# Gated attention and FFN block: small steps of the maxima, means and scales moved or folded, K's ones by DMA, a new order on every engine

### What is the reference?

```python
x = x + tanh(g_xattn) * attention(layernorm(x), ctx, Wq, Wkv, Wout)   # 16 heads of 32, causal
x = x + tanh(g_ffn) * ffn(layernorm(x), w_gate, w_up, w_down, up_index, down_index)

# ffn: every product is of values rounded to fp8
scale = max(abs(x)) / GLOBAL_DIV                     # whole tensor
xr = (x / scale)[:, idx]
scale_x = max(abs(xr), axis=1) / 448                 # one per token
qx = fp8(xr / scale_x)
# weights likewise, one scale per row
g, u = qx @ qw_gate.T * scales, qx @ qw_up.T * scales
t = silu(g) * u
y = fp8(t / scale_t) @ qw_down.T * scales
```

### What does the change do?

- The three bf16 parts of the row maxima (`max_parts`, four steps of 128x32) are made by GpSimd, no longer by VectorE. They are no longer negated: K4's three extra rows hold minus one, written by two DMAs from a constant, no longer one, written by VectorE (`keys_ones`).
- The factor -1/512 of the first layernorm's mean goes into ScalarE's pass that sums (`means1`), and GpSimd's `mean1` is gone. The second layernorm's `mean2` on VectorE is gone: ScalarE's `centred` computes sum - 512 x, and the factor -512 is taken out again in `rstd2_made` and `scale_x`.
- The token scale sx of the gate products is applied by the silu, so VectorE's `gate` is a tensor_tensor instead of a scalar_tensor_tensor.
- The token scale st of the second quantisation is made by ScalarE (`scale_t`, two per sequence) instead of VectorE; its 1/448 goes into the down scale.
- The order of the steps on all five engines and the PSUM banks of nearly all steps are new, and with them which waits are needed. GpSimd's order now starts with `added`, `rstd2_made`, `max_parts`, then `up_scaled` 0 to 5 with `scales1` between, the eight `causal_part`, and `c_low` and `x_low` behind them. On ScalarE silu 0, 1 and 2 stand ahead of `maxima_taken` and `maxima_sent` (before: silu 0 and 1, then these, then silu 2). On TensorE the six gate products stand closer together, with `queries` 1 to 3 moved between other steps; `shifted` 6 and 7 follow `weighted` 0. The weight units are spread anew over the first iterations.

The diff, cut to its core. Of the loops only GpSimd's and VectorE's are shown, without the weight units, VectorE's in the new order alone.

```diff
--- before.py
+++ after.py
...
+        minus_ones = sb("minus_ones", [3 * TT * NH, P], BF16)
...
         k_bank = (bank[6], bank[7])
         q_bank = (bank[4], bank[2])
-        v_bank = (bank[2], bank[1])
-        score_pair = (pairs[2], pairs[1], pairs[0], pairs[2], pairs[0], pairs[1], pairs[0], pairs[1])
-        shifted_pair = (pairs[3], pairs[0], pairs[2], pairs[3], pairs[2], pairs[0], pairs[3], pairs[0])
-        turn_bank = bank[3]
+        v_bank = (bank[2], bank[4])
+        score_pair = (pairs[2], pairs[1], pairs[0], pairs[1], pairs[0], pairs[1], pairs[0], pairs[1])
+        shifted_pair = (pairs[3], pairs[0], pairs[3], pairs[2], pairs[0], pairs[3], pairs[0], pairs[3])
+        turn_bank = bank[0]
         weighted_bank = (bank[3], bank[6])
-        sum_bank = bank[4]
-        wo_bank = (bank[5], bank[3])
-        gate_bank = (bank[6], bank[1], bank[6], bank[0], bank[1], bank[3])
-        up_bank = (bank[4], bank[7], bank[6], bank[4], bank[3], bank[3])
+        sum_bank = bank[5]
+        wo_bank = (bank[6], bank[5])
+        gate_bank = (bank[6], bank[1], bank[2], bank[6], bank[0], bank[7])
+        up_bank = (bank[5], bank[3], bank[5], bank[5], bank[3], bank[2])
         down_bank = (bank[7], bank[5])
-        aw_bank = (4, 6, 7, 6, 0, 0, 3, 1, 6, 1)
-        w_bank = (6, 0, 2, 0, 1, 3, 7, 5, 5, 3, 0, 4, 6, 6, 7, 1)
+        aw_bank = (7, 3, 5, 4, 6, 2, 5, 3, 1, 1)
+        w_bank = (4, 6, 0, 2, 2, 2, 3, 3, 7, 0, 4, 5, 5, 0, 2, 6)
...
+            def keys_ones(i):
+                sp.wait_ge(const, N_CONST_FIRST)
+                sp.dma_start(K4[i][96:99, :, :].rearrange("r h (t s) -> r (h t) s", t=TT), minus_ones[:, :]).then_inc(k_ones[i], 16)
...
-                    pool.tensor_scalar(wscale[:, j, 0:n], wmax[:, j, 0:n], 1.0 / FP8_MAX, tanh_g[:, 1:2],
+                    pool.tensor_scalar(wscale[:, j, 0:n], wmax[:, j, 0:n], FP8_MAX**-2, tanh_g[:, 1:2],
...
-            def mean1(b):
-                pool.wait_ge(sum1_done, 2 * b + 2)
-                pool.tensor_scalar(mean_minus[:, :], sum1[:, :], -1.0 / H, None, ALU.mult).then_inc(mean1_done, 1)
...
+            def max_parts(b):
+                pool.wait_ge(max_done, 8 * b + 8)
+                m = mx[:, :, :].rearrange("p h t -> p (h t)")
+                chained(pool.tensor_copy(m_parts[:, 0, :], m))
+                chained(pool.tensor_tensor(m_rest[:, :], m, m_parts[:, 0, :], ALU.subtract))
+                chained(pool.tensor_copy(m_parts[:, 1, :], m_rest[:, :]))
+                pool.tensor_tensor(m_parts[:, 2, :], m_rest[:, :], m_parts[:, 1, :], ALU.subtract).then_inc(parts_done, 1)
...
-                chained(pool.tensor_scalar(var_eps2[:, :], var2[:, :], 1.0 / H, LN_EPS, ALU.mult, ALU.add))
+                chained(pool.tensor_scalar(var_eps2[:, :], var2[:, :], 1.0 / H**3, LN_EPS, ALU.mult, ALU.add))
...
             for k in range(-6, NB + 1):
-                at(k - 1, up_scaled, 4)
...
-                at(k - 1, up_scaled, 5)
-                at(k + 2, scales1)
-                at(k, causal_part, 0)
...
-                at(k, causal_part, 1)
...
-                at(k, causal_part, 2)
-                at(k, causal_part, 3)
...
-                at(k, causal_part, 4)
-                at(k, causal_part, 5)
-                at(k + 2, c_low)
-                at(k, causal_part, 6)
...
-                at(k, causal_part, 7)
...
-                at(k + 2, x_low, 0)
-                at(k + 2, x_low, 1)
...
-                at(k, normalised_low, 0)
...
-                at(k, normalised_low, 1)
...
+                at(k - 1, added, 0)
...
-                at(k - 1, added, 0)
-                at(k + 3, mean1)
                 at(k, rstd2_made)
...
+                at(k + 1, max_parts)
...
+                at(k - 1, added, 1)
...
                 at(k, up_scaled, 0)
                 at(k, up_scaled, 1)
...
                 at(k, up_scaled, 2)
-                at(k - 1, added, 1)
...
+                at(k + 3, scales1)
                 at(k, up_scaled, 3)
+                at(k, up_scaled, 4)
...
+                at(k, up_scaled, 5)
+                at(k + 1, causal_part, 0)
+                at(k + 1, causal_part, 1)
+                at(k + 1, causal_part, 2)
...
+                at(k + 1, causal_part, 3)
+                at(k + 1, causal_part, 4)
...
+                at(k + 1, causal_part, 5)
+                at(k + 1, causal_part, 6)
+                at(k + 1, causal_part, 7)
+                at(k + 3, c_low)
...
+                at(k + 3, x_low, 0)
+                at(k + 3, x_low, 1)
...
+                at(k + 1, normalised_low, 0)
+                at(k + 1, normalised_low, 1)
...
                     pe.wait_ge(m_stacked, 16 * b + 16)
                 if c == 0 and b:
-                    pe.wait_ge(t_done, 6 * b - 3)
+                    pe.wait_ge(gs_done, 6 * b)
                 if c == 0 and b == 0:
-                    pe.wait_ge(w_taken, 14)
-                if c == 2 and b:
+                    pe.wait_ge(k_ones[0], 16)
+                    pe.wait_ge(k_ones[1], 16)
+                    pe.wait_ge(kl_done, 2 * b + 4)
+                if c == 1 and b == 0:
+                    pe.wait_ge(aw_low, 10)
+                if c == 2:
+                    pe.wait_ge(exp_done, 8 * b + 1)
+                if c == 3 and b:
                     pe.wait_ge(t_done, 6 * b - 2)
-                if c == 3:
-                    pe.wait_ge(exp_done, 8 * b + 1)
                 if c == 4:
+                    pe.wait_ge(exp_done, 8 * b + 2)
+                if c == 5:
                     pe.wait_ge(exp_done, 8 * b + 3)
                 if c == 6:
-                    pe.wait_ge(exp_done, 8 * b + 4)
+                    pe.wait_ge(exp_done, 8 * b + 5)
                 if c == 7:
                     pe.wait_ge(exp_done, 8 * b + 6)
...
-            def sums1(b, t):
+            def means1(b, t):
                 if t == 0:
                     act.wait_ge(x_in, 16 * b + 16)
-                if t == 0 and b:
-                    act.wait_ge(xT_in, 32 * b)
-                act.activation(xcat[:, t, 0:H], xin[:, t, :], ACT.Identity, accum_out=sum1[:, t:t + 1]).then_inc(sum1_done, 1)
+                act.activation(xcat[:, t, 0:H], xin[:, t, :], ACT.Identity, scale=-1.0 / H,
+                               accum_out=mean_minus[:, t:t + 1]).then_inc(mean1_done, 1)
 
             def squares1(b, t):
-                if t == 0:
-                    act.wait_ge(mean1_done, b + 1)
+                act.wait_ge(mean1_done, 2 * b + t + 1)
                 act.activation(xcat[:, t, 0:H], xin[:, t, :], ACT.Square, bias=mean_minus[:, t:t + 1],
...
             def centred(b, t):
-                act.wait_ge(mean2_done, 2 * b + t + 1)
-                act.activation(cx[:, t, :], x1[b % 2][:, t, :], ACT.Identity, bias=mean_minus2[:, t:t + 1]).then_inc(cx_done, 1)
+                act.wait_ge(x1_done, 2 * b + t + 1)
+                act.activation(cx[:, t, :], x1[b % NX][:, t, :], ACT.Identity, bias=sum2[:, b % NX, t:t + 1],
+                               scale=-float(H)).then_inc(cx_done, 1)
 
...
             def silu(b, n):
                 act.wait_ge(gs_done, 6 * b + n + 1)
                 g = gs[:, n % 3, 0:width(n)]
-                act.activation(g, g, ACT.Silu).then_inc(silu_done, 1)
+                act.activation(g, g, ACT.Silu, scale=sx[:, chunk(n)[0]:chunk(n)[0] + 1]).then_inc(silu_done, 1)
 
...
+            def scale_t(b, t):
+                if t == 1:
+                    act.wait_ge(tmax_done, 2 * b + 2)
+                act.activation(st[:, t:t + 1], tm[:, t:t + 1], ACT.Identity, scale=sx[:, t:t + 1]).then_inc(st_done, 1)
...
-            def keys_ones(i):
-                dve.memset(K4[i][96:99, :, :], 1.0).then_inc(k_ones[i], 1)
...
-            def max_parts(b):
-                dve.wait_ge(max_done, 8 * b + 8)
-                m = mx[:, :, :].rearrange("p h t -> p (h t)")
-                chained(dve.tensor_scalar(m_parts[:, 0, :], m, -1.0, None, ALU.mult))
-                chained(dve.scalar_tensor_tensor(out=m_rest[:, :], in0=m, scalar=-1.0, in1=m_parts[:, 0, :],
-                                                 op0=ALU.mult, op1=ALU.subtract))
-                chained(dve.tensor_copy(m_parts[:, 1, :], m_rest[:, :]))
-                dve.tensor_tensor(m_parts[:, 2, :], m_rest[:, :], m_parts[:, 1, :], ALU.subtract).then_inc(parts_done, 1)
...
-                dve.scalar_tensor_tensor(out=x1[b % 2][:, t, :], in0=wo_bank[t], scalar=tanh_g[:, 0:1],
-                                         in1=x1[b % 2][:, t, :], op0=ALU.mult, op1=ALU.add,
-                                         accum_out=sum2[:, t:t + 1]).then_inc(x1_done, 1)
-
-            def mean2(b, t):
-                dve.wait_ge(x1_done, 2 * b + t + 1)
-                dve.tensor_scalar(mean_minus2[:, t:t + 1], sum2[:, t:t + 1], -1.0 / H, None, ALU.mult).then_inc(mean2_done, 1)
+                dve.scalar_tensor_tensor(out=x1[b % NX][:, t, :], in0=wo_bank[t], scalar=tanh_g[:, 0:1],
```

(180 more changed lines are left out.)

919 lines of the change are left out of this document (387 added, 532 removed).

### What did one profiled run look like?

How to read it: one execution, slowest core, us unless ns; L and a number is a source line. 1 busy time by engine, 2 the same in 40 slices (tenths; PEclk the granted TensorE clock), 3 DMA queues, 4 the chain that set the end, 5 groups by cost and what they waited for, 6 DMA issues and landing times.

```text
span 867.8 us, 16289 instructions
## 1 busy us (share of the span) xinstructions
PE 719.1 (83%) x6398; PEld 449.5 (52%) x6398; DVE 744.2 (86%) x1336; ACT 547.1 (63%) x939; POOL 463.2 (53%) x485
## 2 busy tenths in 40 slices
PE   1426777889898989898989899999989898998863
PEld 1324545556564646565656565555656565654421
DVE  7988818689898989898989899898989898999875
ACT  3668356658585767767675849485858585655440
POOL 2767142555646473828292928374655646455541
PEclk9988679899999999999999999999999999999987
DMA  8449539574736472736565645555564635352212
GB/s 284 130 111 181 76 71 137 83 120 97 133 83 131 83 141 61 143 86 123 107 115 103 127 97 120 99 110 114 111 119 93 138 80 104 73 97 55 59 36 57
DMA packets 146656, 93.09 MB, mean 107 GB/s; under 512 B 113556, under 2 KB 118676, under 8 KB 146580
## 3 DMA queue, kind: packets, MB, share of 16 engines
q1 hardware_dynamic: 143188, 85.89, 49.7%
q0 software_dynamic: 1808, 5.77, 2.7%
q10 hardware_dynamic: 1584, 0.39, 0.2%
HBM read 31.86 MB, written 8.40 MB: 46 GB/s over the span
## 4 chain that ended last, share of the span: by engine, by line
PE 40%; POOL 26%; DVE 24%; issue 3%; DMA 3%; ACT 2%; ACTq 1%; POOLq 0%; SPq 0%; DVEq 0%
PE pair L618 21%; POOL PT L510 14%; POOL room L528 6%; PE pair L850 3%; PE pair L851 3%; PE pair L846 3%; DVE rsum L1509 3%; DVE wmax L1393 2%; PE pair L760 2%; DVE mx L1496 2%; POOL x L532 2%; DVE room L1474 2%; DVE R L1520 2%; PE pair L822 2%; DVE room L1341 2%
## 5 line engine op out<-in xcount | busy, mean ns | idle before, releaser
L528 POOL TENSOR_TENSOR room<-room,up_scale 128x512 f32<-128x512 f32 (+1 forms) x96 | 111.4, 1180 | 113.1 <-ACT room L1186 112.7
L510 POOL TENSOR_SCALAR_AFFINE_SELECT PT<-PT 128x512 f32<-128x512 f32 x128 | 141.2, 1133 | 10.0 <-ACT PT L1162 9.5
L1162 ACT ACTIVATE PT<-pair 128x768 f32<-128x768 f32 x128 | 96.4, 809 | 14.5 <-PE pair L797 9.4
L618 PE MATMUL pair<-WgT,room 128*128 128x512 bf16 (+1 forms) x384 | 94.5, 379 | 9.2 <-DMA room<-room 9.2
L618 PE MATMUL pair<-WuT,room 128*128 128x512 bf16 (+1 forms) x384 | 92.5, 363 | 6.3 <-DVE room L1588 6.3
L618 PE MATMUL pair<-xT,WqTh 128*128 128x256 bf16 x512 | 91.1, 280 | 4.3 <-DVE mx L1496 4.3
L1581 DVE SCALAR_TENSOR_TENSOR room<-pair,sx,gate_scale 128x512 f32<-128x512 f32 (+1 forms) x96 | 67.6, 705 | 30.1 <-PE pair L618 25.3
L618 PE MATMUL pair<-WdT,room 128*128 128x512 bf16 x352 | 83.5, 387 | 8.0 <-DMA room<-room 7.5
L1496 DVE TENSOR_REDUCE mx<-pair 128x2 f32<-128x512 f32 x128 | 87.2, 681 | 0.0
L822 PE MATMUL pair<-PT,V 128*32 128x256 f32 (+1 forms) x1024 | 55.1, 333 | 36.3 <-POOL PT L510 36.2
L1186 ACT ACTIVATE room<-room 128x512 f32<-128x512 f32 (+1 forms) x96 | 56.6, 590 | 38.6 <-DVE room L1581 25.8
(11 more groups left out here) (139 smaller groups left out, 1990.0 us busy)
## 6 DMA issues: line engine op xcount, KB each, us to landing
xin<-in_x_dram SPq DMA_DIRECT2D x16, 512.0 KB
K<-kh SPq DMA_DIRECT2D x32, 256.0 KB
Q<-qh SPq DMA_DIRECT2D x32, 256.0 KB, 5.2
x<-in_x_dram SPq DMA_DIRECT2D x16, 512.0 KB, 5.3
out_dram<-x SPq DMA_DIRECT2D x16, 512.0 KB, 3.1
K<-kl SPq DMA_DIRECT2D x16, 256.0 KB
Q<-ql SPq DMA_DIRECT2D x16, 256.0 KB, 5.6
room<-in_L_ffn_w_down_dram SPq DMA_DIRECT2D x4, 704.0 KB, 6.6
```

The lines of the kernel that those rows point to most:

```text
L510: pool.affine_select(out=view, in_=view, compare_op=ALU.is_ge, fill=0.0, base=0, pattern=[[0, 2], [0, 2], [1, P]], channel_multiplier=-1). ...
L528: pool.tensor_tensor(g, g, up_scale[:, chunk(n)[1]], ALU.mult).then_inc(slw_done, 1)
L618: last = pe.matmul(out_ap, lhs, rhs, start=(fresh and n == 0), stop=(n == len(terms) - 1), skip_group_check=not fresh)
L1162: act.activation(head_columns(ring(b, c), 0, 384), head_columns(shifted_pair[c][:, :], 0, 384), ACT.Exp, scale=SCALE).then_inc(exp_done, 1)
```

### How long did it take before?

| | before |
|---|---|
| time, median of 3 runs | 867.05 us (862.45 to 867.85) |
| profiled execution, its time | 869.72 us |
| its span | 867.8 us |
| PE busy | 719.1 us (83%) |
| DVE busy | 744.2 us (86%) |
| ACT busy | 547.1 us (63%) |
| POOL busy | 463.2 us (53%) |
| chain that ended last | PE 40%, POOL 26%, DVE 24% |
| first and last RECIPROCAL of the row sums (L1509, once per sequence, 16) | start at 129.3 and 812.8 us |
| TensorE's waits from 400 to 600 us, the longest: pair L822 (`weighted`) for POOL PT L510 (`causal_part`) | 13.8 us in 15 waits |
| DVE from 400 to 600 us, the four steps of `max_parts` (L1501, L1502, L1504, L1505) | 3.0 us in all, x4 each |
| DVE from 400 to 600 us, `mean2` (L1535) | 1.2 us, x8 |
| the same for POOL over the whole span: `mean1` (L490) | 3.6 us, x16, mean 224 ns |

### Did it help?

The edit saved 3.6% of the run time.

The kernel after took 834.84 us (834.68 to 835.46, 4 runs) against 866.75 us (862.45 to 867.85, 4 runs) before: ratio 0.9642, 95% interval 0.9609 to 0.9675, 32 us less. 840 us with a range of 816 to 864 us was forecast.

A forecast was written before the change was run, and what follows sets the result against it. A period was taken as held open by a chain through TensorE, GpSimd and VectorE, with TensorE's 41.7 us a floor; 1.8 us less in each of 15 periods gave 867 - 27 = 840 us, range 816 to 864 us.

The forecast's parts named there:

- the gain per period: In each steady period of 45.6 us: about half of TensorE's idle 3.9 us given back, 1.8 us, over 15 periods 27 us.
- a floor: TensorE's 41.7 us of work in each 45.6 us period stay, so it can give back at most its idle 3.9 us.
- The term that was mis-sized: VectorE per period: st 1.5 us, gate passes 0.4 us, max_parts 0.7 us and mean2 0.3 us taken away, 2.9 us.
- The run-in and the run-out: Run-in of 129 us and run-out of 55 us: nothing counted, though the new order can move them a few us either way.
- The step on GpSimd's stretch: GpSimd between first silu and weighted sums: one addition of 1.24 us and the context's low part of 0.65 us leave it.
- One reading of the chain before: Chain leaves TensorE for GpSimd after the first silu, returns by the weighted sums and VectorE's reciprocal.
- The way to the other side: Maxima from GpSimd reach TensorE late: periods stay near 45.6 us, run-in 8 us longer, about 876 us; slower by over 1% 0.08.

### Why was the prediction right, and which of its terms were not?

- The likeliest time, 840 us, was 5 us above the measured 834.84 us, and the gain per period, forecast as 1.8 us, was 1.68 us in the profiled executions (45.57 to 43.89 us). The prediction took TensorE's work, 41.7 us per period, as a floor that the change leaves alone. This is borne out: over ten whole periods it was busy 41.9 us per period before and 42.0 us after, of 45.6 and 43.5 us.
- The main cause of the outcome is the small steps taken off VectorE: with them alone in the old order of steps the kernel took 848.3 us, 16 us less than before, with the new order alone 858.7 us, 6 us less, and with both 834.8 us. The steps on top of the new order are worth 24 us.
- The term that was mis-sized: the steps were summed by their lengths, 2.9 us per period, as if a microsecond of VectorE counted alike everywhere. It does not. The four steps that split the row maxima (max_parts), 0.7 us together, cost 14 us of run time when they alone are put back on VectorE in the new order (848.8 us): there they stand between the first gate pass and the down scale, on the chain of waits, and the period grew by 0.76 us. Moved alone in the old order they are worth nothing (867.0 us). The scale of the second quantisation (st), counted as 1.5 us, is the reverse: put back alone in the new order it costs 3 us or nothing (837.6 us), and moved alone in the old order it is worth 19 us (848.5 us).
- That the time came out near is luck in two places. The gain was set at about half of TensorE's idle 3.9 us per period, and nothing in the prediction shows why it should be half. The run-in and the run-out were counted as nothing, and together they fell by 9.3 of the 34.5 us between the profiled executions; a part of that may belong to the execution profiled before, as old-order kernels that gained nothing had run-ins of 124.9 and 126.8 us and not 129.3 us.
- Of st the 1.5 us were for the most part not work. A step of one element per partition took 159 ns at the shortest and 1028 ns at the longest. It reads two operands in SBUF, and the two steps of the period read closely ended with a GpSimd step: at 487.03 us on both engines, and at 494.86 us against 494.84 us. What its removal changed in the old order is where VectorE's long passes with two SBUF inputs meet GpSimd's causal cuts. In the kernel before three cuts of eight took 2.0 us and the others 0.6 to 0.9 us; with st moved a cut took 0.84 us in the mean instead of 1.13 us. The cuts stand on the chain of the kernel before, st does not, and the 1.5 us by which most periods became shorter all lie between GpSimd's first up scale and the reciprocal of the row sums (21.4 to 19.9 us). That the engines hold each other up is shown by these starts and ends. That it makes up all of the 19 us is read from the traces, and no run holds the cuts apart from VectorE's passes with st in its place.
- That VectorE and GpSimd hold each other up agrees with the Trainium skill, SBUF — State Buffer, section "Who interferes with whom": "A DVE instruction with two SBUF inputs contends with a GpSimd instruction that reads SBUF", and the second to start blocks until the first has ended. Its further statement that a tensor_reduce does not contend on trn2 is seen too: two cuts beside the 1.61 us reduction started 0.58 us apart.
- The step on GpSimd's stretch is not borne out. It was forecast that 1.9 us off it (one addition and the context's low part moved) shorten the chain. Those two moves alone in the old order gave 867.0 us, no gain, because the addition then waited up to 7.85 us for VectorE's second down scale. In the new order that down scale stands right behind the first gate pass, and the addition waited 0.32 us for it in the period read. The same two moves undone in the new order cost 49 us, for the most part because GpSimd then waits 3.2 us per period, on the chain, for an input that ScalarE makes only behind its eight exponentials. So what the two moves are worth in the new order is not known. GpSimd's cuts and VectorE's reciprocal are off the chain there.
- One reading of the chain before was off. The prediction has it reach GpSimd after the first silu. It reaches GpSimd after the third (silu from 480.77 us, the up scale behind it from 481.37 us), which stood behind the passing on of the row maxima. GpSimd was idle for 0.29 us there; no run moved this silu alone.
- The way to the other side, that the maxima's parts made by GpSimd would come too late for TensorE, did not occur: the four steps take 0.2 us each there, end at 456.44 us in the period read, before the second addition starts at 456.76 us, and the period fell. Nor did the run-in grow by 8 us: it fell from 129.3 to 122.3 us, for which nothing had been counted, and the run-out fell by 2.3 us.
- Left open: which move of the order the 8 us belong to that steps and order are worth beyond their sum, as the order was only changed as a whole but for GpSimd's two steps; and in the new order the 7 us or more of the 24 us that the maxima's parts (14 us) and st (3 us or nothing) leave over, as the means and the gate pass were not put back alone. The writing of K's ones by DMA was not run alone either.

### What carries over to other kernels?

Don't price a small step by its share of a busy engine: find whether it stands on the chain of waits. In the new order 0.7 us per period behind the first gate pass cost 14 us, and the two steps of st, 0.8 us per period elsewhere on the same engine, cost 3 us or nothing. After the order changes, ask anew for each step, as the chain is another one; and move a step only together with the order of the engine that feeds it. The tiny VectorE step whose time varied from 159 to 1028 ns here was mostly a wait for GpSimd: where a step's time varies like that, look at what GpSimd runs at that moment, and which long two-input passes meet GpSimd's work behind it.

### What was not expected of the hardware?

- GpSimd's cut of 128x512 took 0.63 us beside a VectorE reduction and up to 2.04 us beside a VectorE pass with two SBUF inputs (128x1408, 1.6 to 1.9 us). In the kernel after two of eight cuts still meet one, at 1.7 to 1.8 us.
- VectorE's bf16 tensor_scalar of 128x1408 took 0.59 us at one place of the period and 1.36 us at another, in the kernel after. It has one SBUF input. The long one starts at 465.25 us, with a GpSimd up scale of 1.00 us from 465.23 us, the short one at 474.69 us, 0.12 us before the last cut ends. The Trainium skill, SBUF — State Buffer, section "Who interferes with whom", names tensor_scalar among the operations that can take the shared port in a faster mode, which fits, but no run here separates it.
- Both engines' busy times hold such waits: GpSimd's busy time fell from 463.2 to 445.5 us although it took over max_parts, 16 times four steps of some 0.2 us, against 3.6 us of `mean1` that it lost. Its 128 cuts alone fell from 141.2 to 109.1 us.
